# Router of an expert layer: four chunks of the model width on four 32-column parts of the array, and gate and up weights loaded after the token stores

### What is the reference?

```python
def _L0_ffn_ref(hid, gate_w, u, g, d):          # 16 experts, top 2, inner width 56
    x = hid.reshape(-1, H)
    logits = x @ gate_w.T                        # 512 -> 16, the router
    probs = softmax(logits)
    vals, idx = top_k(probs, 2)
    vals = vals / sum(vals)
    w = zeros(bs, 16).at[rows, idx].set(vals)
    h = silu(x @ g.T) * (x @ u.T)                # per expert
    return einsum('bei,hei,be->bh', h, d_r, w)

x = x + attn_a(layernorm(x))
x = x + ffn(layernorm(x))
x = x + attn_b(layernorm(x))
x = x + ffn(layernorm(x))
```

### Which lines change?

Each chunk of the width now has its own 32 columns of the array (the 16 gate columns padded with zeros) and writes its own 32 PSUM partitions, without accumulation. The evacuation to `lgT` covers 128 partitions; a float32 matmul with a 0/1 matrix `pick` takes the place of the transpose and sums the four chunks. `pick` comes with the tables, so TensorE waits for the tables before its first instruction of the layer. The gate and up weights are loaded after all 16 token stores. Six of the eight statistics that VectorE took at the start of the second expert layer are taken in the last group of the attention before it.

```diff
+ROUTER_COLS = P // KT
+AHEAD_STATS = (GT * AHEAD_GROUPS[0], TILES - 2)
-        self.r_raw = buf("f_r_raw", [P, KT, EXPERTS])
+        self.r_raw = buf("f_r_raw", [P, KT, ROUTER_COLS])
-        lgT = buf("lgT", [EXPERTS, GROUP])
+        lgT = buf("lgT", [P, GROUP])
-        lgT_ps = psum[0:EXPERTS, 3, :]
+        lgT_ps = psum[:, 3, :]
             for t in range(TILES):
                 sp.wait_ge(*at("xn", t + 1))
                 sp.dma_start(xn_d[t * P:(t + 1) * P, :], xn_of(t)).then_inc(entry.stored[t % STORES], 16)
-                if t % 4 == 3:
-                    load_weights(t // 4)
+            for k in range(WEIGHT_PARTS):
+                load_weights(k)
             if M is not None:
...
-            for t in range(GT * AHEAD, TILES):
+            for t in range(AHEAD_STATS[run], TILES):
                 entry.stat(dve, t)
...
                 for k in range(KT):
-                    ins = pe.matmul(lgT_ps, entry.r_raw[:, k, :], xT[:, g % 2, k, :], start=k == 0, stop=k == KT - 1)
+                    part = slice(ROUTER_COLS * k, ROUTER_COLS * (k + 1))
+                    ins = pe.matmul(lgT_ps[part, :], entry.r_raw[:, k, :], xT[:, g % 2, k, :], start=True, stop=True)
                 ins.then_inc(s["lgT"], 1)
...
                 for t in range(GT):
-                    ins = pe.transpose(lg_ps[:, t, :], lgT[:, t * P:(t + 1) * P], ident[0:EXPERTS, 0:EXPERTS])
+                    ins = pe.matmul(lg_ps[:, t, :], lgT[:, t * P:(t + 1) * P], table["pick"], start=True, stop=True)
                 ins.then_inc(s["logits"], 1)
...
             pe.wait_ge(entry.consts_in, 16)
+            pe.wait_ge(*at("tables_in", 16))
...
                     differ(u, t)
+                    if is_last(g) and ST + t - 2 in range(ST, AHEAD_STATS[1]):
+                        dve.wait_ge(s["o_added"], QPG * (u - 1))
+                        entry.stat(dve, ST + t - 2)
...
+        "pick": part % ROUTER_COLS == ids[None, :],
-        "gate_w": rows(np.asarray(L0_ffn_gate_w).T, KT),
+        "gate_w": rows(np.pad(np.asarray(L0_ffn_gate_w).T, ((0, 0), (0, ROUTER_COLS - EXPERTS))), KT),
```

More of the change, by code:

```diff
@@ L51 @@
 TABLES = {"experts": EXPERTS, "slots": SLOT_COLS, "lanes": P, "upto": EXPERTS * EXPERTS, "row": 1, "tile": PAIRS,
-          "before": P, "ones": P}
+          "before": P, "ones": P, "pick": EXPERTS}
+ROUTER_COLS = P // KT
 ds = bass.ds
```

### What did one profiled run look like?

One profiled execution on the slowest core, in us unless ns is written; L12 is line 12 of the kernel. 1 busy time (PEld: TensorE's weight loads), 2 busy tenths in 40 slices (PEclk: granted clock), 3 DMA queues, 4 the chain that ended last, 5 costly groups with the idle time before them and its releaser, 6 DMA issues. The chain is left out here.

```text
span 1342.0 us, 19570 instructions
## 1 busy us (share of the span) xinstructions
PE 1170.7 (87%) x6410; PEld 938.6 (70%) x6410; DVE 764.6 (57%) x1407; ACT 470.3 (35%) x1212; POOL 383.0 (29%) x338
## 2 busy tenths in 40 slices
PE   6998999999989699869899999999999997379910
PEld 5887777777753589548788888888888884279900
DVE  6302656565856244468586566665666667545444
ACT  3201887787852344233321211212112102154300
POOL 3001353443510545153021212212132100155245
PEclk9999999999999789879999999999999999779965
DMA  7000021111146576453121112111121006167567
GB/s 285 0 0 32 5 75 39 39 39 39 41 139 226 177 234 214 155 169 104 39 74 45 48 32 63 48 47 47 31 63 48 9 1 233 62 210 239 178 196 250
DMA packets 57370, 133.48 MB, mean 99 GB/s; under 512 B 9927, under 2 KB 10055, under 8 KB 56144
## 3 DMA queue, kind: packets, MB, share of 16 engines
q1 hardware_dynamic: 44656, 98.93, 21.9%
q0 software_dynamic: 12640, 33.58, 8.9%
HBM read 101.01 MB, written 39.32 MB: 105 GB/s over the span
## 5 line engine op out<-in xcount | busy, mean ns | idle before, releaser
L1711 DVE SCALAR_TENSOR_TENSOR x_sb<-psum,h_small,x_sb 128x512 f32<-128x512 f32 x256 | 191.7, 749 | 15.3
L930 POOL DMA_INDIRECT f_xg<-xn,f_idx x94 | 97.9, 1041 | 187.9 <-DVE f_idx L1091 107.0
L1261 PE MATMUL psum<-f_gu,f_xT 128*128 x752 | 108.8, 291 | 0.6 <-issue 0.3
L547 POOL TENSOR_TENSOR a_prob<-a_prob,a_rsum 128x512 f32<-128x512 f32 x64 | 66.7, 1042 | 139.4 <-DVE a_rsum L477 139.3
L64 PE MATMUL psum<-h_q_hi,b_xT_hi 128*128 128x512 f32 x256 | 101.5, 396 | 1.6 <-DVE h_q_lo L81 1.6
L1261 PEld LDWEIGHTS psum<-f_gu,f_xT 128*128 128x128 f32 x752 | 99.0, 205 | 5.4 <-issue 3.9
L66 PE MATMUL psum<-h_q_hi,b_xT_lo 128*128 128x512 f32 x256 | 100.0, 391 | 0.0
L65 PE MATMUL psum<-h_q_lo,b_xT_hi 128*128 128x512 f32 x256 | 99.8, 390 | 0.0
L411 ACT ACTIVATE a_prob<-a_prob,a_shift 128x128 f32<-128x128 f32 x256 | 99.4, 397 | 0.7
L987 ACT ACTIVATE f_xT<-psum 128x512 f32<-128x512 f32 x94 | 56.0, 595 | 90.3 <-PE psum L1246 90.3
L1698 DVE TENSOR_TENSOR spare<-psum,spare 128x512 f32<-128x512 f32 x64 | 44.3, 692 | 72.4 <-PE psum L66 72.4
(11 more groups left out here) (231 smaller groups left out, 2862.4 us busy)
## 6 DMA issues: line engine op xcount, KB each, us to landing
y<-f_yo SPq DMA_DIRECT2D x94, 256.0 KB, 2.5
f_raw<-in_wB SPq DMA_DIRECT2D x80, 256.0 KB, 2.7
f_raw<-in_wpT SPq DMA_DIRECT2D x8, 1024.0 KB, 5.2
f_yo<-in_down SPq DMA_DIRECT2D x16, 512.0 KB, 4.9
f_gu<-in_gate_up SPq DMA_DIRECT2D x8, 896.0 KB, 8.9
xn<-f_xg SPq DMA_DIRECT2D x24, 256.0 KB, 8.2
out<-x_sb SPq DMA_DIRECT2D x8, 512.0 KB, 4.5
x_sb<-in_x SPq DMA_DIRECT2D x3, 1024.0 KB, 12.6
```

The source lines that it names most:

```text
L547: pool.tensor_tensor(p, p, rsum[:, u % 2, :].unsqueeze(2).broadcast_to([P, HPS, P]), ALU.mult).then_inc(s["normed"], 1)
L930: pool.indirect_dma_start(out=xg[:, j % RING, :], out_offset=None, in_=xn_d, in_offset=bass.IndirectOffsetOnAxis(ap=idx[:, j:j + 1].bitcas ...
L1261: ins = pe.matmul(gu_ps[q % 2][:, j % QUAD, :], xTs[:, j % XT, k * P:(k + 1) * P], gu[:, ds(expert[j], 1), k * PAIR:(k + 1) * PAIR].squeez ...
L1711: dve.scalar_tensor_tensor(xt, psum[:, 4 + r, :], prob[:, t % 2, r:r + 1], xt, ALU.mult, ALU.add).then_inc(s["o_added"], 1)
```

### What were the times without the change?

| | |
|---|---|
| median of 3 runs | 1341.6 us (1339.97 to 1346.16) |
| the profiled execution | 1343.96 us, its span 1342.0 us, mean granted TensorE clock 0.944 |
| busy share of the span | TensorE 87%, weight loads 70%, VectorE 57%, ScalarE 35%, GpSimd 29% |
| router matmuls, line 1180 | 64 records (two for each float32 matmul), 1.2% of the chain that ended last |
| loads of gate and up weights | 8 of 896 KB each, 4 in each expert layer, median 8.9 us from issue to landing |
| stores of normalized tiles | 4 issues of 4 tiles by the timeline, 256 KB a tile |
| first of 40 slices of the span | 285 GB/s at a DMA busy share of 0.7 |

### What did the forecast say?

The prediction took one serial loop of router, turning and ScalarE evacuations, 6.84 us a group, to set the time where the change acts. Second layer -3.5 us and first layer -3.0 us gave -6.5 us: 1335.0 us, range 1326 to 1343.

### Faster or slower?

Run time went down by 0.51%.

The change made the kernel slightly faster: median 1337.39 us of 20 runs (1334.34 to 1341.95) against 1345.33 us of 20 runs before (1339.66 to 1349.81). The ratio is 0.9949, 95% interval 0.9935 to 0.9963; of 1345 us that is 6.9 us less (5.0 to 8.7); the two medians lie 7.9 us apart. The profiled execution after has a span of 1334.8 us, 7.2 us under that of before.

A forecast was written before the change was run, and what follows sets the result against it.

The forecast's parts named there:

- The sum: Whole kernel: the second layer's -3.5 us and the first layer's -3.0 us make -6.5 us.
- the routing of the second expert layer: Second layer: -4.2 us from three router groups, +0.5 and +0.6 us given back, less crowded stores; about -3.5 us.
- five slots for the eight passes: Router group: in-order issue leaves five slots of 0.45 us, about 2.2 us instead of 3.61 us; 1.4 us less a group.
- near 1.1 us: Router group, less likely case: column parts fully side by side, which would give 2.5 us.
- the turn-back of logits is exposed once a layer: Return of router logits: grows from 0.41 us to about 0.9 us, on the path once a layer, costing 0.5 us.
- the wait for the tables: Head of layer: turning waits until 1120.61 us instead of starting at 1117.27 us; first router about 1.2 us later.
- The first group gains nothing: First router group of a layer: late start and possible slow running cancel its saving; the three others gain 4.2 us.
- The statistic in the tail of the attention: Attention before the second layer: one statistic moved there delays its final additions by about 0.6 us.
- the first layer keeps 3.0 us: First layer: at most -3.7 us, less 0.7 us for loads queued behind gate and up weights, leaving -3.0 us.
- The way to end slower that was named: Whole kernel: parts run one after another while waits, dearer turn-back and late shares remain; near 1347 us, slower chance 0.08.

### Why was the prediction right in its sum, partly by luck, and wrong in three of its terms?

**Main cause.** The four column parts of the router run side by side: a group of eight passes, two for each of its four float32 matmuls, takes 1.06 us of TensorE where it took 3.61 us. For the last group of the second layer ScalarE starts to evacuate the logits 1.13 us behind the router's start, 3.65 us before. With only the column parts undone, and all else of the change kept, the kernel takes 1350.58 us instead of 1337.39 us. So the column parts alone are worth about 13 us, and the rest of the change costs: without the parts the kernel is 0.43% slower than before the change (ratio 1.0043, 1.0021 to 1.0064).

**The sum.** 6.5 us less were forecast, and the ratio 0.9949 (0.9935 to 0.9963) is 6.9 us less. The time of 1335.0 us was counted from the median of three runs, 1341.6 us; over 20 runs the kernel before takes 1345.33 us, from which the same gain leads to about 1339 us (1337.39 us measured). The sign and size are right, but in the traced executions the terms are not: the routing of the second expert layer gained 5.69 us where 3.5 us were forecast for that layer, and the first layer, for which 3.0 us of gain were forecast, reaches its first gather of sorted tokens 0.76 us later (56.09 and 55.33 us behind its start). Together that is 4.9 us; 2.49 us more of the traced 7.2 us lie behind the second layer's first gather, where the change alters nothing. So the sum is right in part by luck.

**Wrong: five slots for the eight passes.** The forecast held that the second pass of a float32 matmul in one column part keeps the next part waiting, so 2.2 us for a group; it named 1.06 us (as "near 1.1 us") only as the less likely case. All eight weight loads of a group start within 0.16 us and all eight matmuls lie within 1.06 us, so no part waited for another's second pass. Of TensorE's tiles the Trainium skill says (TensorEngine Tiling (Array Packing), Overview) that a small dimension of 32 or less allows up to four times the speed. The trace agrees with 3.61 / 1.06 = 3.4 times.

**Wrong: the turn-back of logits is exposed once a layer.** The turn-back brings the router's result back to one row a token. That it takes longer was right: 1.07 us instead of 0.41 us for a group (0.9 us was forecast). But it is exposed in every group. The prediction had ScalarE's evacuations release each router; in the trace of before only the second router of the second layer clearly waits for them (0.54 us). Ahead of the third and fourth routers, TensorE's turn-back and rank end within 0.1 us of ScalarE's last evacuation, as these rows of before show for the third (evacuation, turn-back, rank, router):

```profile
1136.84 1.05 ACT L950 ACTIVATE f_xT<-psum 128x512 f32<-128x512 f32 x2
1136.99 0.42 PE L1188 MATMUL psum<-ident,f_lgT 16*128 16x16 f32 x4 [0.22 <-ACT f_lgT L957]
...
1137.38 0.56 PE L1199 MATMUL psum<-f_both,f_ones 128*128 128x256 bf16 x4
...
1137.94 3.61 PE L1180 MATMUL psum<-f_xT,f_r_raw 128*16 128x512 f32 x8
```

So a longer turn-back comes onto the path at once. With the column parts alone undone and the longer turn-back kept, the router takes 3.62 us again, but one group follows the other after 7.42 us and not 6.84 us. After the change TensorE's own order of turning, turn-back, rank and router fills the group but for 0.26 us of waiting for ScalarE. So a group takes 4.81 us instead of 6.84 us: 2.0 us less, not the 2.55 us by which the router shrank. That is still more than the 1.4 us that was forecast.

**Mis-sized, but with the right result for the first group: the wait for the tables.** TensorE's wait for the tables at the head of each layer was forecast to make the first router 1.2 us late; in the second layer it starts 7.89 us behind the layer's start instead of 5.57 us, 2.3 us later. The part that the forecast lacked fits the clock during the turning of tokens: TensorE stood idle for 6.01 us before it and then ran at a granted clock of 0.50, the 1.2 GHz level, from 1121.6 to 1125.3 us, so four tiles took 3.65 us to turn instead of 2.04 us. The forecast had thought of a slow clock for the router alone. With the wait moved to the first turn-back of logits they took 2.04 us again, and the layer's routing became 2.54 us shorter. "The first group gains nothing" did hold: the second router starts 13.90 us behind the layer's start, 14.04 us before. The statistic in the tail of the attention (0.6 us were forecast) is there: the last additions start 1.93 us behind the last multiplication by the keys, 1.33 us before.

**Wrong: the first layer keeps 3.0 us.** In this layer TensorE also computes a matrix M, in matmuls called shares, before the sorted list is inverted and tokens are gathered. The prediction saw that the loads for M would queue behind the gate and up weights, and took off 0.7 us. They took all: the last rank starts 27.46 us behind the layer's start where it started after 33.04 us, but then TensorE waits 5.45 us for the loads of M, and the shares start after 33.21 us, 33.19 us before. The weights, 3.67 MB, used to be moved between the token stores (DMA engines busy at 1.01 from 399 to 409 us); loaded late, they leave the DMA engines half idle there (0.53) and then stand ahead of M. Two runs show the cause. With the weights back in their old place the shares start 28.41 us behind the layer's start, at 1332.0 us for the kernel; with the loads of M put ahead of the late weights 29.37 us, at 1331.15 us. On the order itself the Trainium skill says (DMA: Bandwidth & Descriptors, Queues, rings and completion order) that each DMA engine takes the descriptors of one ring in ring order. The trace agrees: in the first layer the second load of each pair for M lands a median 11.9 us after its issue behind the late weights, and 6.2 us with four of the five pairs issued ahead of them.

**The way to end slower that was named** (parts one after another, with the waits, the dearer turn-back and the late shares remaining, near 1347 us) did not happen, but most of these costs were real: with the parts undone the kernel took 1350.58 us, about 5 us more than before the change, although its shares waited for no loads.

**Left open.** Behind the second layer's first gather the traced execution is 2.49 us shorter than before (170.38 and 172.87 us), where the change alters nothing. 1.9 us of it stand at one store of expert outputs, which takes 3.92 us of the chain before and 2.01 us of the chain after; why is open. The kernels with one part of the change undone or moved have 170.56 to 172.11 us there, so single executions scatter by up to 1.7 us. The earlier statistics were not undone alone, nor were the early loads and the later wait for the tables tried together.

### What carries over to other kernels?

When a product with a narrow output accumulates over chunks, try giving each chunk its own column part of the array and summing them in a matmul that is needed anyway; then look at how close the other paths of the loop were before, as a step that ended just in time is exposed as soon as it grows. A load that is moved later in a shared queue also moves everything issued behind it: look for the first consumer of those, and whether the earlier place was filling idle time of the DMA engines. A wait put ahead of TensorE's first instruction of a stage cost more here than the wait, as TensorE then ran at the low clock; so put it at the first instruction that needs the data.

### What did the runs show of the hardware?

A group of eight router passes on four column parts took 1.06 us at the full granted clock, and 1.94 us at the granted clock of 0.50, about the ratio of the two levels; accumulating in one part, the same passes took 3.62 us. So the float32 passes of different column parts overlapped, and all eight weight loads of a group started within 0.16 us. After the 5.45 us wait for M TensorE's granted clock was 0.50 from 419 to 424 us, and the shares took 19.84 us instead of 19.11 us. With the weights loaded early again the wait was 0.64 us and the shares took 20.42 us, at 0.50 from 417 to 422 us, so the length of that wait alone does not set their time; TensorE was busy for only 1.55 of the 5 us from 412 to 417 us there.
